# Three shared units instead of five after the routed loop of an adaLN + SSM + MoE kernel

**Profile.** The page is one execution under the profiler, slowest core; times in us unless marked ns, Lnnn a source line. Parts: engine busy times, 40 slices in busy tenths (PEclk is TensorE's granted clock), DMA queues, the critical chain, the costliest instruction groups (busy, mean ns, idle before and its releaser), DMA issues.

```text
span 190.7 us, 5153 instructions
## 1 busy us (share of the span) xinstructions
PE 157.9 (83%) x1357; PEld 120.3 (63%) x1357; DVE 132.3 (69%) x574; ACT 117.8 (62%) x322; POOL 113.3 (59%) x164
## 2 busy tenths in 40 slices
PE   0540796786799999999639999999999999999692
PEld 0420584553455554444239999999999999984251
DVE  2999999999995369981327667667667667541465
ACT  3166376745459749785207878878878878845200
POOL 4325349964687877777600678778778778772000
PEclk9999999999999999999957999999999999999999
DMA  5955994122163444342122222222222221001855
GB/s 179 334 202 159 256 397 177 43 46 57 42 98 85 111 107 91 87 121 89 56 65 52 67 67 69 78 72 69 79 65 63 70 72 55 30 22 53 258 196 157
DMA packets 28169, 20.96 MB, mean 110 GB/s; under 512 B 12127, under 2 KB 23659, under 8 KB 28155
## 3 DMA queue, kind: packets, MB, share of 16 engines
q1 hardware_dynamic: 25440, 15.80, 29.2%
q0 software_dynamic: 2272, 4.24, 7.2%
q10 hardware_dynamic: 442, 0.76, 1.2%
HBM read 12.80 MB, written 6.34 MB: 100 GB/s over the span
## 4 chain that ended last, share of the span: by engine, by line
PE 44%; DVE 18%; issue 11%; POOL 9%; DMA 8%; SPq 8%; ACT 1%; POOLq 0%; DVEq 0%
PE psY L1257 10%; PE psG L1257 9%; SPq L320 7%; POOL expert_rows L420 7%; DMA w_raw<-expert_results 3%; PE psU L1241 3%; PE psU L1242 3%; PE psU L1240 3%; DVE xh L833 2%; PE psY L1145 2%; DVE gs L787 2%; DVE gs L784 2%; DMA fst<-in_first 1%; DMA expert_rows<-rows,pos 1%; PE psA L1226 1%
## 5 line engine op out<-in xcount | busy, mean ns | idle before, releaser
L462 POOL DMA_INDIRECT expert_results<-results,to_row x39 | 38.9, 997 | 20.8 <-issue 9.9
L420 POOL DMA_INDIRECT expert_rows<-rows,pos x32 | 32.1, 1002 | 10.3 <-issue 8.3
L628 ACT ACTIVATE hs<-psU,b_now 128x128 f32<-128x128 f32 x80 | 22.9, 369 | 11.6 <-PE psU L1242 8.9
L547 ACT ACTIVATE hs<-psU,par 128x512 f32<-128x512 f32 x32 | 21.8, 687 | 9.1 <-PE psU L1131 9.1
L999 DVE COPY gs<-w1hl 128x1024 f16 x39 | 17.7, 454 | 11.3 <-issue 10.6
L1257 PE MATMUL psY<-gd,hs 128*128 128x128 f32 x160 | 22.2, 282 | 0.0
L1145 PE MATMUL psY<-hs,w_raw 128*128 128x512 f32 x42 | 21.1, 592 | 0.0
L1257 PE MATMUL psG<-gd,hs 128*128 128x128 f32 x152 | 21.1, 282 | 0.0
L1257 PEld LDWEIGHTS psY<-gd,hs 128*128 128x128 f32 x160 | 19.4, 192 | 0.0
L1257 PEld LDWEIGHTS psG<-gd,hs 128*128 128x128 f32 x152 | 18.5, 192 | 0.0
L455 POOL COPY to_row<-tags 128x1 int32 (+1 forms) x39 | 13.3, 342 | 6.1 <-DVE tags L993 5.9
(11 more groups left out here) (249 smaller groups left out, 451.3 us busy)
## 6 DMA issues: line engine op xcount, KB each, us to landing
w_raw<-in_w SPq DMA_DIRECT2D x20, 256.0 KB, 6.1
xg<-expert_rows SPq DMA_DIRECT2D x39, 65.0 KB, 1.8
x_sb<-in_x SPq DMA_DIRECT2D x4, 256.0 KB, 4.8
mtab<-modulation SPq DMA_DIRECT2D x8, 128.0 KB, 3.5
w_raw<-expert_results SPq DMA_DIRECT2D x4, 256.0 KB, 6.6
w_raw<-expert_results SPq DMA_DIRECT2D x2, 512.0 KB, 6.1
expert_results<-results,to_row POOLq DMA_INDIRECT x39, 2.2
expert_rows<-empty SPq DMA_DIRECT2D x9, 65.0 KB, 1.8
```

The source lines that it names most:

```text
L420: g.indirect_dma_start(rows_dram, bass.IndirectOffsetOnAxis(ap=pos[:, n:n + 1], axis=0), rows[:, n // TOPK, n % TOPK, 0:ROW], None).then_i ...
L462: g.indirect_dma_start(back_dram, bass.IndirectOffsetOnAxis(ap=to_row[:, n:n + 1], axis=0), yg[:, n, :], None, bounds_check=T * TOPK - 1, ...
L547: s.activation(hs[:, u % 4, :], hidden_of(u)[:], ACT.Gelu, bias=p_("b1")[:, r:r + 1], scale=1.0 / WSCALE).then_inc(act_done, 1)
L628: last = s.activation(hs[:, n, ch * P:ch * P + P], routedU[n][:, ch * P:ch * P + P], ACT.Gelu, bias=b1_now[:, n, ch:ch + 1], scale=1.0 / W ...
```

**Starting point.**

| | before |
|---|---|
| median of 3 runs | 191.98 us |
| profiled execution | 192.53 us |
| its span | 190.7 us |
| PE busy | 157.9 us (83%) |
| DVE busy | 132.3 us (69%) |
| ACT busy | 117.8 us (62%) |
| POOL busy | 113.3 us (59%) |

**Task.**

```python
mod = (_silu(c) @ wmod).reshape(8, 6, 1, -1)
sa, ca, ga, sb, cb, gb = (mod[:, k] for k in range(6))   # ga, gb kept off zero (0.25)
h = _layernorm(x) * (1 + ca) + sa
x = x + ga * ssm(h, A_real, A_imag, B, C)                # h_t = a*h_{t-1} + B u_t; y = Re(C h)
h = _layernorm(x) * (1 + cb) + sb
xf = h.reshape(2048, 128)
sh = _gelu(einsum('td,sdh->sth', xf, sW1) + sb1)         # 2 shared experts, hidden 512
shared = (einsum('sth,shd->std', sh, sW2) + sb2).mean(axis=0)
topk_vals, topk_idx = top_k(xf @ rW + rb, 2)
w = softmax(topk_vals) on the chosen experts, else 0
y = einsum('eth,ehd->etd', _gelu(einsum('td,edh->eth', xf, W1) + b1), W2) + b2
out = x + gb * (shared + einsum('te,etd->td', w, y))
```

**Patch.** Units 27 and 28 move from behind the loop to the stretch in front of it, so that 17 and not 15 units follow the scan before the loop, and three (29 to 31) come after it. The jobs' bounds, `BEFORE` and all loops over units follow from the one constant. The number of units, their work and the number of jobs are the same.

```diff
-BEHIND = 5
+BEHIND = 3
 JOBS = ([(g, UNITS_G * g, UNITS_G * (g + 1)) for g in range(NG - 1)]
         + [(NG - 1, UNITS_G * (NG - 1), UNITS - BEHIND), (NG - 1, UNITS - BEHIND, UNITS)])
 BEFORE = JOBS[-1][1]
```

**Outcome.** Change in run time: +1.2%.

The kernel after took 194.45 us (four runs, 193.69 to 195.07) against 191.95 us (four runs, 191.44 to 192.21) before: a ratio of 1.0123, 95% interval 1.0087 to 1.0159, so slower by a little over 1%. Timed again on another chip it took 193.54 us (ten runs, 192.25 to 194.94) against 192.29 us (19 runs), a ratio of 1.0059 (1.0018 to 1.0100). The ratios leave out runs that lie more than 1.5% above the fastest of their kernel: three of 23 and one of 19 runs of before (194.50 to 194.94 us), and four of ten (193.85 to 194.63 us) of the kernel with two units left out.

A forecast was written before the change was run, and what follows sets the result against it. It took TensorE, at its granted clock, to pace the loop and the sums, with the moved work itself worth nothing; -1.5 us in front and +2.1 us behind gave +0.6 us, 192.5 us, range 190.3 to 193.5 us.

The forecast's parts named there:

- the loss behind the loop: Behind the loop: idle time grows to 3.7 us, the clock falls, and the sums lose about 2.1 us (1.9 to 2.3).
- the gain in front: At the loop's start: the clock stays at full instead of falling to half, which saves an estimated 1.5 us, at most 2.3.
- with 1.4 us of idle time left I expect the clock to stay at full there: In front of the loop: two more units leave TensorE 1.4 us idle, too little for the clock to fall.
- on no path at either end: Both loop ends: the two units delay nothing, as DMA or fetched results come later; as plain work the move is worth nothing.

**Why the prediction was wrong.**

**The main cause of the outcome.** Moving two shared units from behind the loop to its front made the kernel 0.6 to 1.2% slower in two measurements, because TensorE then waits 3.8 to 4.0 us behind the loop for the fetched results instead of 0.8 us, its granted clock falls from 1.00 to 0.50, and TensorE's sums of these results, which set the pace of the kernel's end, take 8.5 to 8.7 us instead of 6.3 us. Fifteen useless matmuls in that wait brought the sums back to 6.28 us and the kernel to 192.15 us, a ratio to before of 0.9997 (0.9974 to 1.0021).

**Right: the loss behind the loop.** The forecast was an idle time of 3.7 us (measured 3.77), a fall of the clock ahead of the sums (it fell 1.5 us after the last transposition), and 1.9 to 2.3 us lost on them (2.25, and 2.38 in a second profile). The size rests on the sums' work staying at half speed for some 4.6 us, as it had at the start of the loop; it was 4.6 and 4.8 us here, but 3.4 us in the kernel with two units left out altogether, so the close match is in part luck. The Trainium skill, page "TensorE: Matmul & The Clock Gate", section "HAM oscillation — how this bites in real kernels", describes the pattern, work that ends ahead of a wait for DMA so that the next work starts at the lower clock. The trace agrees: the first pair of sum matmuls behind the wait took 2.07 us, and 1.12 us in the profile with the filler.

**Wrong: the gain in front.** The failing step is "with 1.4 us of idle time left I expect the clock to stay at full there", worth 1.5 us in the sum. In the profile of the measured outcome 1.78 us of idle time were left, and the clock survived them, but fell 2.4 us later, when TensorE already worked on the first tiles, 28 to 78% busy. Half speed then lasted 3.4 us, and the loop came out 0.29 us later than before. The term was +0.29 instead of -1.5, and +0.29 + 2.25 = +2.5 us is the whole difference of the two spans, where the forecast had +0.6 us (which makes 192.6 us and not 192.5). The forecast looked at the wait alone; the sparse work behind it, paced by DMA and by VectorE's copies, belongs to the same stretch. That this sparse work is why the clock fell there is read from one profile; in another kernel with a wait of 1.67 us and first tiles as sparse it held.

**The size of the gain was sound, its certainty was not.** In a second profile of the same kernel the clock held, and the loop ran 1.64 us early (forecast 1.5); that execution took 193.55 us, span +1.0 us. With 14 useless matmuls (3.2 us, as much as two units) in front of the loop of the kernel before, five of eight runs took 190.10 to 190.21 us and three 191.17 to 191.67 us, against 192.40 us of before. With seven useless matmuls in front of the loop of the kernel after, which leave 0.19 us of the wait, and fifteen behind it, all four runs took 190.13 to 190.42 us. The prediction took one value for a term that varies: it was +0.29 and -1.64 us in two profiles of the kernel after, -0.46 us in the kernel after with filler behind the loop, and -0.82 us even in a kernel whose front was that of before and in which only two units behind the loop were left out. The range ended at 193.5 us because no full miss of the term was allowed for: +0.3 + 2.3 us would have been 194.6 us. On the second chip the same kernel's median, 193.54 us, lies at that edge, so how far it missed is in part the luck of the executions.

**Half right: "on no path at either end".** In the profile that the forecast was read from, the fetch came last, by 0.76 us. The return from the last indirect DMA to the sums varies, though: 8.5 to 9.1 us in four profiles, at most 7.2 us in two. In the kernel before, five units and their transpositions keep TensorE busy until 8.05 us after that DMA's issue. So in a short return they are what the sums wait for, and moving two away can save up to 0.9 us (an estimate, 8.05 - 7.16). With filler in front on the kernel before it was so: the sums followed the transpositions without a wait, 7.88 us after the issue. With one short return and a clock that happened to hold, the kernel with three units behind the loop and filler in front took 189.76 us, the shortest run of all.

**What stays open.** The last indirect DMA landed after 3.8 us in both profiles of after and after 3.3 us with the filler behind the loop, and after 2.1 us in before and in the two others whose chain shows it. The kernel with three units behind and filler in front had 2.14 us, so the number of units alone does not set it, and in after the following fetch was shorter by as much (4.47 us against 6.11). What makes the return long or short was not tried. The filler behind the loop and the kernel after were timed on different chips, each against before; their intervals, 0.9974 to 1.0021 against 1.0087 to 1.0159 and 1.0018 to 1.0100, are apart in the first measurement and just overlap in the second.

**What to carry to other kernels.**

Work that is "off the path" can still carry the clock: before moving TensorE's work out of a wait, look at what TensorE does next and how long it will have been idle or sparse by then, and price the next stretch at half speed (here 2.3 us for 6.3 us of sums). For a wait in front of a loop count the thinly filled first iterations with it; here a wait shortened to 1.7 us still left two groups of times (190.1 to 190.2 and 191.2 to 191.7 us), while closing it, with filler behind the loop too, gave times within 0.3 us, though in four runs only. Where a term depends on whether and when the clock falls, give it several values with chances, and take a second profile before believing any of them.

**What the runs showed of the hardware.**

- The granted clock fell at very different times after TensorE had stopped: 2.4 us in before and 4.3 us in the kernel with two units left out, whose front is the same code; 1.5 us and 2.1 us behind the loop in the two profiles of after. It did not fall at all in 2.12 us of idle time in one profile. The same code met both early and late falls, so the moment is not set by the kernel alone.
- The clock also fell while TensorE worked: at about 100.5 us in after, behind a microsecond that was 78% busy, and at about 179.6 us in the kernel with two units left out, 1.1 us into the sums, which had begun behind 2.15 us of idle time. It came back 3.4 to 6.8 us after it had fallen.
- Only 1.00 and 0.50 were seen in windows that a change does not cut, that is 2.4 and 1.2 GHz. The Trainium skill, page "TensorE: Matmul & The Clock Gate", section "What's actually happening", says that the ratio of the activity gate has only two values; the rows here agree.
- Fourteen matmuls (3.2 us) whose results nobody reads made the kernel before 0.9% faster (a ratio of 0.9908, 0.9876 to 0.9940; medians 190.20 us and 192.40 us).
